# A Mamba-2 mixer with a ternary feed-forward block: the state decay moved in GpSimd's order, and a rewritten closing stage

## The edit

In slots of chunks 1 to 6 that have no unit, the decay of the state is issued right behind the mask, ahead of the sums of squares and of the low halves; in slots with a unit it stays where it was. In the closing stage ScalarE takes the magnitude and the sign straight from PSUM, with the factor 128 in the magnitude's scale; VectorE truncates, and clips once, behind the truncation; the layer norm is applied by ScalarE with a scale and a shift, which GpSimd forms.

```diff
--- before.py
+++ after.py
@@ -453,6 +453,12 @@
 
                 pool.sem_inc(sem["waited"], 1)
 
+            def decay_state(hs, c, tb):
+                pool.wait_ge(sem["yoff"], 7 * hs + c)
+                pool.wait_ge(sem["s_new"], 7 * hs + c)
+                pool.tensor_tensor(heads(state[:, :]), heads(state[:, :]), per_head(tb[:, 3, c, :]),
+                                   ALU.mult).then_inc(sem["s_dec"], 1)
+
             def out_scale(hs):
                 pool.wait_ge(sem["raw_in"], 16 * (2 * hs + 2))
                 carry_wait()
@@ -551,6 +557,9 @@
                         if c < NCH - 1 or more:
 
                             mask(n + 1, (c + 1) % 2, 8 * g + (8 * half + c + 1) // 2 + 1)
+                        unit = c in UNIT_SLOTS and UNIT_SLOTS.index(c) < units(half, last)
+                        if 0 < c < NCH - 1 and not unit:
+                            decay_state(hs, c, tb)
                         if not start and n <= SLOTS - NCH:
                             square_sum(n - 1, (c - 1) % NCH, n <= NCH)
                         s = split_in(c, half, last)
@@ -566,12 +575,8 @@
                             out_low(hs)
                         if 2 <= c < 2 + XT and more:
                             gate_low(hs + 1, c - 2)
-                        if 0 < c < NCH - 1:
-                            k = 7 * hs + c
-                            pool.wait_ge(sem["yoff"], k)
-                            pool.wait_ge(sem["s_new"], k)
-                            pool.tensor_tensor(heads(state[:, :]), heads(state[:, :]), per_head(tb[:, 3, c, :]),
-                                               ALU.mult).then_inc(sem["s_dec"], 1)
+                        if 0 < c < NCH - 1 and unit:
+                            decay_state(hs, c, tb)
                         if last and half == 1 and c >= 2:
                             first_scale(c - 2)
                             if c >= 3:
@@ -1299,7 +1304,7 @@
 def ffn(nc, sb, o):
     acc, ssq, ident, mhalf, unit_raw, unit_wh, unit_wl = (o[k] for k in ("acc", "ssq", "ident", "mhalf", "unit_raw", "unit_wh", "unit_wl"))
     xt_h, xt_l, bn, mv, veps, rstd, psum = (o[k] for k in ("xt_h", "xt_l", "bn", "mv", "veps", "rstd", "psum"))
-    w_unit, w_down, out, x1, main = (o[k] for k in ("w_unit", "w_down", "out", "x1", "sem"))
+    w_unit, w_down, out, x1, shift, main = (o[k] for k in ("w_unit", "w_down", "out", "x1", "shift", "sem"))
     NEXT = PRE + 10 * (GROUPS - 1) + XT
     inner = ExitStack()
     with inner:
@@ -1308,7 +1313,7 @@
 
         names = (
             "f_in0 f_in1 down0 down1 f_tanh f_gated f_v f_clip f_abs f_sign f_round f_over f_floor f_q f_dh f_dl "
-            "f_down f_dv f_dabs f_dsign f_dround f_dover f_dfloor f_dq f_stats2 f_veps2 f_rstd2 f_ln f_out stored"
+            "f_down f_dabs f_dsign f_dround f_dover f_dfloor f_dq f_dclip f_stats2 f_veps2 f_rstd2 f_shift2 f_ln f_out stored"
         ).split()
         sem = {n: inner.enter_context(nc.semaphore(n)) for n in names}
         q = t("q", [128, FT, TOK], F32R)
@@ -1377,6 +1382,9 @@
             for c in range(NCH):
                 pool.wait_ge(sem["f_veps2"], c + 1)
                 pool.tensor_tensor(rstd[:, c:c + 1], veps[:, c:c + 1], mhalf[:, c:c + 1], ALU.pow).then_inc(sem["f_rstd2"], 1)
+                pool.wait_ge(sem["f_rstd2"], c + 1)
+                pool.tensor_scalar(shift[:, 0, c:c + 1], mv[:, c, 0:1], rstd[:, c:c + 1], -1.0, ALU.mult, ALU.mult
+                                   ).then_inc(sem["f_shift2"], 1)
                 pool.wait_ge(sem["f_ln"], c + 1)
                 pool.tensor_tensor(acc[:, c, :], acc[:, c, :], x1[:, c, :], ALU.add).then_inc(sem["f_out"], 1)
 
@@ -1409,11 +1417,25 @@
                 act.activation(sign[:, :], v[:, :], ACT.Sign).then_inc(sem["f_sign"], 1)
             down_high(0, 0, 0)
             tiles(act, tile)
+
+            def out_norm(c):
+                act.wait_ge(sem["f_shift2"], c + 1)
+                act.activation(acc[:, c, :], acc[:, c, :], ACT.Identity, bias=shift[:, 0, c:c + 1], scale=rstd[:, c:c + 1]
+                               ).then_inc(sem["f_ln"], 1)
+
+            act.wait_ge(sem["f_q"], FT)
             for c in range(NCH):
-                act.wait_ge(sem["f_dv"], c + 1)
                 s = slice(512 * (c % 2), 512 * (c % 2) + 512)
-                act.activation(mag[:, s], v[:, s], ACT.Abs).then_inc(sem["f_dabs"], 1)
-                act.activation(sign[:, s], v[:, s], ACT.Sign).then_inc(sem["f_dsign"], 1)
+                act.wait_ge(sem["f_down"], c + 1)
+                if c >= 2:
+                    act.wait_ge(sem["f_dover"], c - 1)
+                act.activation(mag[:, s], psum[:, (c + 4) % 8, :], ACT.Abs, scale=128.0).then_inc(sem["f_dabs"], 1)
+                if c >= 2:
+                    act.wait_ge(sem["f_dq"], c - 1)
+                act.activation(sign[:, s], psum[:, (c + 4) % 8, :], ACT.Sign).then_inc(sem["f_dsign"], 1)
+                if c:
+                    out_norm(c - 1)
+            out_norm(NCH - 1)
 
         @block.vector
         def _(dve):
@@ -1443,41 +1465,17 @@
             tiles(dve, tile)
             dve.wait_ge(sem["f_q"], FT)
 
-            def clip_top(c):
+            for c in range(NCH):
                 s = slice(512 * (c % 2), 512 * (c % 2) + 512)
-                dve.wait_ge(sem["f_down"], c + 1)
-                if c >= 2:
-                    dve.wait_ge(sem["f_dsign"], c - 1)
-                    dve.wait_ge(sem["f_dq"], c - 1)
-                dve.tensor_scalar(v[:, s], psum[:, (c + 4) % 8, :], 128.0, 127.0, ALU.mult, ALU.min).then_inc(sem["f_v"], 1)
-
-            def clip_bottom(c):
-                s = slice(512 * (c % 2), 512 * (c % 2) + 512)
-                dve.wait_ge(sem["f_v"], FT + c + 1)
-                dve.tensor_scalar(v[:, s], v[:, s], -128.0, None, ALU.max).then_inc(sem["f_dv"], 1)
-
-            def norm_int8(c):
-                dve.wait_ge(sem["f_rstd2"], c + 1)
-                dve.tensor_scalar(acc[:, c, :], acc[:, c, :], mv[:, c, 0:1], rstd[:, c:c + 1], ALU.subtract, ALU.mult
-                                  ).then_inc(sem["f_ln"], 1)
-
-            clip_top(0)
-            clip_bottom(0)
-            for c in range(NCH):
-                truncate(acc[:, c, :], slice(512 * (c % 2), 512 * (c % 2) + 512), c, "d")
-                if c:
-                    norm_int8(c - 1)
-                if c + 1 < NCH:
-                    clip_top(c + 1)
+                truncate(whole[:, s], s, c, "d")
                 dve.wait_ge(sem["f_dq"], c + 1)
+                dve.tensor_scalar(acc[:, c, :], whole[:, s], 127.0, -128.0, ALU.min, ALU.max).then_inc(sem["f_dclip"], 1)
+                dve.wait_ge(sem["f_dclip"], c + 1)
                 dve.bn_stats(bn[:, c, :], acc[:, c, :]).then_inc(sem["f_stats2"], 1)
-                if c + 1 < NCH:
-                    clip_bottom(c + 1)
                 dve.wait_ge(sem["f_stats2"], 2 * c + 1)
                 dve.bn_aggr(mv[:, c, :], bn[:, c, :]).then_inc(sem["f_stats2"], 1)
                 dve.wait_ge(sem["f_stats2"], 2 * c + 2)
                 dve.tensor_scalar(veps[:, c:c + 1], mv[:, c, 1:2], LN_EPS, None, ALU.add).then_inc(sem["f_veps2"], 1)
-            norm_int8(NCH - 1)
 
         @block.tensor
         def _(pe):
```

## The program it belongs to

```python
# x: 1024 tokens x 512; mixer: 128 heads of 64, 8 groups, state 128, chunks of 128 tokens
x = x + _layernorm(_L0_attn_ref(_layernorm(x), ...))
x = x + _layernorm(_L0_ffn_ref(_layernorm(x), ...))

# in the mixer: the state handed from chunk to chunk
states = jnp.einsum('bclhn,bclhp->bchpn', B_decay, xch)
new_states = jnp.einsum('bhij,bjhpn->bihpn', decay_chunk, states_cat)
Y_off = jnp.einsum('bclhn,bchpn->bclhp', Cch, states) * state_decay[..., None]

# in the feed-forward block
inter = jax.nn.silu(gate) * up
inter_q = jnp.trunc(jnp.clip(inter * 128.0, -128.0, 127.0)).astype(jnp.int8)
down = jnp.einsum('bsi,hi->bsh', inter_q.astype(jnp.float32), w_down)
out = jnp.trunc(jnp.clip(down * 128.0, -128.0, 127.0)).astype(jnp.int8)
```

## Where the time went without the edit

| what | value |
|---|---|
| median of 3 executions | 1856.69 us (1850.74 to 1856.87) |
| the profiled execution | 1855.33 us, its span 1853.6 us |
| granted TensorE clock, mean | 0.991 |
| busy: TensorE, VectorE, ScalarE, GpSimd | 1790.4, 1489.7, 987.1, 1253.8 us |
| TensorE busy between 600 and 1200 us | 597.27 us, clock 1.00 |
| VectorE's waits for the state decay (L573) | 120.0 us, 49 waits, longest 4.2 |
| TensorE's weight loads' waits for a unit's low half, 200 to 1560 us | 4.9 us, 15 waits |
| TensorE, VectorE busy between 1825.0 and 1853.6 us | 10.43, 21.63 us |

### Profiler output for the unedited kernel

One profiled execution on the slowest core, in us unless ns is written; L12 is line 12 of the kernel. 1 busy time (PEld: TensorE's weight loads), 2 busy tenths in 40 slices (PEclk: granted clock), 3 DMA queues, 4 the chain that ended last, 5 costly groups with the idle time before them and its releaser, 6 DMA issues. The chain is left out here.

```text
span 1853.6 us, 28577 instructions
## 1 busy us (share of the span) xinstructions
PE 1790.4 (97%) x9796; PEld 1415.6 (76%) x9796; DVE 1489.7 (80%) x2088; ACT 987.1 (53%) x2103; POOL 1253.8 (68%) x1195
## 2 busy tenths in 40 slices
PE   6999999999999999999999999999999999988996
PEld 5777777777777777777777777777777777776884
DVE  6688787887887887888788888887888878785778
ACT  5565555565555555555556565555555555543431
POOL 3766768677676767676768677676777776753433
PEclk9999999999999999999999999999999999999998
DMA  3432233232323232332323332323223323412211
GB/s 110 145 100 95 91 103 98 94 100 82 113 78 106 89 111 94 97 98 94 106 90 96 108 101 63 112 97 106 86 97 112 97 89 102 127 41 74 68 35 46
DMA packets 115167, 173.67 MB, mean 94 GB/s; under 512 B 13008, under 2 KB 76880, under 8 KB 110928
## 3 DMA queue, kind: packets, MB, share of 16 engines
q1 hardware_dynamic: 115024, 171.85, 29.4%
HBM read 166.44 MB, written 5.24 MB: 93 GB/s over the span
## 5 line engine op out<-in xcount | busy, mean ns | idle before, releaser
L635 ACT ACTIVATE abc<-abc,tabs 128x128 f32<-128x128 f32 x1024 | 312.7, 388 | 35.0 <-POOL abc L494 35.0
L819 DVE SCALAR_TENSOR_TENSOR xch<-psum,cw,xch 128x1023 f32<-128x1023 f32 x186 | 238.0, 1280 | 84.2 <-ACT xch L602 81.9
L1078 PE MATMUL psum<-xt_h,unit_wh 128*128 128x512 f32 (+1 forms) x664 | 260.8, 393 | 2.5 <-DVE xt_l L303 1.4
L1078 PE MATMUL psum<-xt_h,unit_wl 128*128 128x512 f32 (+1 forms) x664 | 258.5, 389 | 0.0
L1078 PE MATMUL psum<-xt_l,unit_wh 128*128 128x512 f32 (+1 forms) x664 | 258.3, 389 | 0.0
L494 POOL TENSOR_SCALAR_AFFINE_SELECT abc<-abc 128x1024 f32<-128x1024 f32 x128 | 173.2, 1353 | 108.6 <-DMA abc<-acs_scratch 108.5
L548 POOL TENSOR_TENSOR xdt<-xtok,tabs 128x512 f32<-128x512 f32 x128 | 194.1, 1516 | 59.4 <-ACT xtok L640 59.3
L846 DVE TENSOR_TENSOR abc<-abc,gb 128x1024 f32<-128x1024 f32 x128 | 214.8, 1678 | 23.4 <-ACT gb L643 21.0
L544 POOL TENSOR_TENSOR xdec<-xtok,tabs 128x512 f32<-128x512 f32 x112 | 138.0, 1232 | 119.3 <-ACT xtok L640 119.1
L1078 PE MATMUL psum<-out_wh,zt_h 128*128 128x512 f32 x512 | 213.9, 418 | 3.3 <-DVE zt_l L862 3.2
L1078 PE MATMUL psum<-xt_h,gate_wh 128*128 128x512 f32 x512 | 206.6, 403 | 0.0
(11 more groups left out here) (180 smaller groups left out, 4157.4 us busy)
## 6 DMA issues: line engine op xcount, KB each, us to landing
abc<-acs_scratch SPq DMA_DIRECT2D x128, 512.0 KB, 4.5
row_decay<-decay_scratch SPq DMA_DIRECT2D x224, 128.0 KB, 3.2
unit_raw<-w_unit SPq DMA_DIRECT2D x79, 256.0 KB, 2.8
raw<-w_out SPq DMA_DIRECT2D x16, 1026.0 KB, 7.6
raw<-w_gate SPq DMA_DIRECT2D x16, 1024.0 KB, 4.8
f_raw<-w_unit SPq DMA_DIRECT2D x20, 256.0 KB, 2.7
down_raw<-w_down SPq DMA_DIRECT2D x11, 256.0 KB, 3.0
acc<-x SPq DMA_DIRECT2D x2, 1024.0 KB, 6.6
```

The source lines that it names most:

```text
L635: last = act.activation(abc[c % 2][:, h, :], abc[c % 2][:, h, :], ACT.Exp, bias=tabs[half][:, 0, c, h:h + 1])
L819: dve.scalar_tensor_tensor(dst[:, j:TOK], prod[:, 0:TOK - j], w[:, 3 - j:4 - j], dst[:, j:TOK], ALU.mult, ALU.add).then_inc(sem["tap"], 1)
L1078: mm = pe.matmul(dst, a, b, start=(first and i == 0), stop=(last and i == n - 1))
```

## On the chip

The edit cost 0.97% of the run time.

| | before | after |
|---|---|---|
| median | 1855.74 us (1850.74 to 1856.87, 4 runs) | 1872.51 us (1869.71 to 1878.57, 4 runs) |
| ratio | 1 | 1.0097, 95% interval 1.0075 to 1.0118 |
| span of the profiled execution | 1853.6 us | 1868.0 us |
| granted TensorE clock, mean | 0.991 | 0.992 |
| TensorE busy between 600 and 1200 us | 597.27 us | 590.01 us |

The account below looks back on a forecast made before the run. The prediction took TensorE to set the pace in the mixer loop. From 1856.7 us it added 17.8 us for the decay's move and took off 7.5 us for the closing stage: 1867 us, range 1848 to 1880.

Parts of the forecast that it names:

- TensorE bounds the mixer, so ending VectorE's 120 us of waits for the decay gains next to nothing: Mixer loop: TensorE is busy 597.3 of 600 us, so VectorE's 120.0 us in 49 waits is mostly off the path.
- The move costs TensorE about 1 us in each slot without slack and little in the others: Mixer, chunks 2 and 5: the 1.04 us decay delays the low half; TensorE stands about 1.0 us, elsewhere little or nothing.
- The count: Mixer half steps, alternately tight and loose: 8 at 2.1 us and 7 at 0.6 us, about 21 us lost.
- Some of the 21 us is absorbed, which leaves 17 to 18: Mixer: of the estimated 21 us loss some should be absorbed, leaving 17 to 18 us; 17.8 in the sum.
- The closing stage gives 7.5 us: Closing stage: VectorE keeps up with TensorE, so the last add starts near 1842.3 instead of 1849.88, a gain of 7.5 us.
- VectorE's 4.2 us a chunk: Closing stage: VectorE's work without two clip passes and the normalisation, one clip after truncation, against TensorE's 5.0 us a chunk.
- VectorE, freed earlier, runs the others ahead, TensorE never stands, and the kernel takes 1848 us: Mixer rival: VectorE freed 3 to 4 us earlier, subtractions sooner, only the closing gain left: 1848 us; no separate chance given.

## Afterwards

### Why the prediction was right, and where its terms were off

The main cause: GpSimd's decay of the state, moved ahead of the low half of the next projection unit, delays that low half by 1.0 us in the slots of chunks 2 and 5. TensorE sets the pace. Before, half steps of 99.15 us (tight) and of 100.3 us (loose) took turns: in the tight ones the low half ended at 619.81 us and TensorE started the unit at 619.91 us, so 0.1 us of slack met a delay of 1.0 us and TensorE stood still. The waits of TensorE's matmuls for a unit's low half rose to 15.0 us in 21 waits, where they had none in the mixer before, and 14 half steps took 1418.5 us instead of 1396.8. With the move alone the kernel took 1875.6 us against 1857.2. With the whole change, but the low half put ahead of the sums of squares and the decay left in its new early place, the waits fell to 0.3 us and the kernel from 1872.5 to 1848.8 us.

**TensorE bounds the mixer, so ending VectorE's 120 us of waits for the decay gains next to nothing: right.** That wait fell to 19.5 us, and VectorE's waits for ScalarE rose by 89.9 us in its place. The repaired order shows the limit: with 16.7 us left of that wait its 14 half steps took 1395.5 us against 1396.8 before, and the kernel took 5.4 us less than the one with the old mixer and the same new closing stage.

**The move costs TensorE about 1 us in each slot without slack and little in the others: right.** The forecast put the decay's 1.04 us ahead of the low half. In the slot of chunk 2 the decay took 1.47 us there, and the sums of squares behind it took 0.44 us less than before, so the low half came 1.02 us later. That these two cancel was not foreseen, and is luck. The gap from one TensorE start to the next in front of such a unit, 0.23 us where nothing waits, became 1.17 us and 1.38 us (0.23 and 0.38 before) in the slots of chunks 2 and 5 of tight half steps, and 0.31 and 0.78 us in loose ones (0.23 before). That is 1.9 us for a tight half step, where 2.1 were forecast, and 0.6 us for a loose one, the 0.6 us that the forecast held without a row behind it. The count was turned round: of 15 half steps 7 are tight and 8 loose. The 14 that were timed have 7 of each, but the first of them has no such gap, which makes 7 x 1.9 + 6 x 0.6 = 16.9 us of gaps in front of units. They grew by 21.7 us. Of the rest, 1.45 us lie in the first half step, and need not come from the move: with the old mixer and the new closing stage it was 1.3 us longer too. Some 3 us lie in smaller gaps that were not traced one by one.

**Some of the 21 us is absorbed, which leaves 17 to 18: met in its size, but not inside the loop.** With the move alone the kernel took 18.4 us more in medians. Inside the 14 half steps nothing was absorbed: they took 20.0 us more with the move alone and 21.7 us more with the whole change. TensorE's delay reaches the next low half too. By the waits, ScalarE's first tap waits for TensorE's unit (114.0 us in all), VectorE's taps wait for ScalarE (101.2 us), and GpSimd's products wait for ScalarE's copy to tokens (113.4 us), and the mask and the low half stand behind these products in GpSimd's order. So the next tight slot is as tight as the one before: the gap in the slot of chunk 2 is 1.16 to 1.19 us in each of the seven tight half steps. What came back lies behind the loop. From the start of the fifteenth half step to the end of the last quantised tile the three kernels with the early decay took 308.8 to 310.5 us, and the three with the old one 312.1 to 314.9 us. The prediction names no such place, so that its size was met is in part luck; why that stretch is shorter is not shown.

**The closing stage gives 7.5 us: wrong in its size.** It gave 2.3 us in the two profiles (50.4 to 48.1 us), and 3.1 us in medians with only that stage changed. The step that failed is VectorE's 4.2 us a chunk. Such a figure holds only with a clip at the duration of such a pass with nothing beside it, 0.43 us. In the new order GpSimd's residual add of the chunk before starts 0.4 us ahead of the clip, and the clip then takes 1.40 us, so VectorE needs 5.09 us a chunk and not 4.2, about as much as the 5.0 us of TensorE, and it never catches up. With the add held until the next clip is done, the clip took 0.43 us in all eight chunks, the stage 43.0 us, 7.4 us less than before and so about what was forecast, and the kernel 1847.8 us against 1857.2.

The Trainium skill, "SBUF — State Buffer", section "Who interferes with whom", says that VectorE's tensor_scalar can enter a mode in which it needs the port pair that it shares with GpSimd, and that whichever instruction began first keeps it to its end while the other stands. The trace agrees on the clip: it ends 0.28 to 0.29 us behind the add's end, 1.37 to 1.41 us after its own start, and takes 0.43 us when no add runs.

**VectorE, freed earlier, runs the others ahead, TensorE never stands, and the kernel takes 1848 us: this way to the other side did not come about.** VectorE was freed, but the low half came later all the same. A kernel of 1848.8 us needed the low half ahead of the sums of squares.

Together: 21.7 us more in the 14 half steps, 2.3 us less in the closing stage, 3.4 us less between the two, and 1.6 us less before the first half step make the 14.4 us between the two profiled spans. The last of these means nothing: the first half step starts at 92.6 us in one kernel with the old mixer too, against 94.1 to 94.3 us in the two others. The forecast, 10 us slower, lay on the right side. Against the fifteen executions of the kernel before, the whole change cost 15.3 us, which is 18.4 us for the move less 3.1 us for the closing stage. Of the 5 us that the forecast missed, over 4 are the closing stage's.

### What to carry to other kernels

An engine that is idle a third of the time can still have no slack at one instruction: before an instruction is put ahead of others on it, look at when what stands behind it is needed by the engine that sets the pace, to the tenth of a microsecond. Here 0.1 us of slack against an added 1.0 us decided the sign, and an order that put the urgent subtraction next, and the sums of squares last, had the early decay and no standing TensorE. When a stage's work is re-cut between VectorE and GpSimd, price each pass by what runs beside it in the new order, not by its duration in the old one.

### What the runs showed of the hardware

A 128 x 512 float32 clip on VectorE, two operations from SBUF to SBUF, took 0.43 us alone and 1.37 to 1.41 us when GpSimd's 128 x 512 add had begun 0.42 us earlier. In the kernel before, the statistics pass that began at 1837.12 us, 0.44 us behind an add's start, took 0.68 us, as it does without an add, so only some forms of pass are held up.

The add itself took 1.26 us alone and 1.51 to 1.55 us in the order in which the clip followed it. The clip need not be the cause. There the add also began while VectorE's product of two SBUF tiles was still running (1859.10 to 1859.79 us, the add from 1859.40). Held back until this product and the clip were done, the add took 1.26 to 1.30 us, as in the kernel before, although VectorE's rounding pass met its end and was itself held up to 0.68 us. So the product is the likelier cause of the longer add, but no run separates the two.
